# Weights and sums of the longest sorted neighbour lists, shared between VectorE and GpSimd, in a graph kernel on eight cores

## What was changed

The multiply and the sum of the hub's 16-slot rows (part 0) are issued by GpSimd. The other three parts stay on VectorE, each with a multiply that waits for its own list size's last merge, and a sum of its own. `ORDER` is another string throughout: in it the second batch's steps from the last merges on are `bat` 26, `f2 b2`, `bat` 27, `red` 2, `wm` 3, `red` 3, `wz`, `f1`, `f2`, with the scatters of row tiles 6, 7 and 0 among them; the first batch's hub is finished (`wz`, `f1`, `f2`) during the second batch's merges 13 to 22.

```diff
-    "nAAWDAnAnDXDDDADUADDUUUMDDAAWDDADUDTRBDMMBUATDUUUUMWADAADgBBMBBMMBMBRksNUsMsNsMNUUUSsDSSUsDssMUssDsS"
...
-    "OEtOOYpQttqOtQqOttQtOtjYtpQtqtEOqjqEqpqqiqqiYii"
+    "AnAWnDDDADUnDAAADADAMTMDWXDDADABBMDDMDBgDRTDAADDBABMMMBMBBRskNsSWSsNMSsDsMNsSsADSsMsADsDAshDDsSDUssD"
...
+    "qQYtQqtpttQtittOqttiqEtYqtYjYqttOpGOqtEtYqYqOqqOifiYj"
@@ weigh (the plan's)
             for part in range(len(HUB_PARTS)):
                 add("q", "wm", b, blk, part)
-            add("q", "red", b)
+                add("q", "red", b, part)
@@
+        def by_pool(part):
+            return part == 0
+
+        def sorted_by(part):
+            return max(i for i, (size, _, _) in enumerate(HUB_STAGES) if size == HUB_SLOTS[part])
@@ VectorE, weigh
-                    w.wait_ge(v_bat, nth["bat", b, len(HUB_STAGES) - 1] + 1)
-                    w.wait_ge(a_bat, MOVED[b][-1])
+                    stage = sorted_by(i)
+                    w.wait_ge(v_bat, nth["bat", b, stage] + 1)
+                    w.wait_ge(a_bat, MOVED[b][stage])
@@ VectorE
-            def add_up(b):
-
-                w.wait_ge(v_wm, 1 + max(nth["wm", b, "hub", part] for part in range(len(HUB_PARTS))))
-                first = hub_part(b, 0)
-                for part, slots in ((3, 8), (2, 4), (1, 2)):
-                    e.tensor_tensor(first[:, 0:slots, :], first[:, 0:slots, :], first[:, slots:2 * slots, :],
-                                    ALU.add).then_inc(v_in, own.up())
-                    n0, nn, _ = HUB_PARTS[part]
-                    e.tensor_reduce(RED[b][:, n0:n0 + nn], hub_part(b, part).rearrange("p d n -> p n d"), AX, ALU.add)
+            def add_up(b, part):
+
+                w.wait_ge(*weighed(b, "hub", part))
+                v = hub_part(b, part)
+                n0, nn, _ = HUB_PARTS[part]
+                to = RED[b][:, n0:n0 + nn]
+                if part:
+                    e.tensor_reduce(to, v.rearrange("p d n -> p n d"), AX, ALU.add).then_inc(v_red, 1)
+                    return
@@ GpSimd
+            def weigh_hub(b, part):
+
+                v = hub_part(b, part)
+                nn = v.shape[2]
+                at = CO_AT[part]
+                w.wait_ge(*co_made(b, part))
+                stage = sorted_by(part)
+                w.wait_ge(v_bat, nth["bat", b, stage] + 1)
+                w.wait_ge(a_bat, MOVED[b][stage])
+                e.tensor_tensor(v, v, CO[:, at:at + HUB_SLOTS[part] * nn].rearrange("p (d n) -> p d n", n=nn),
+                                ALU.mult).then_inc(o_wm, 1)
+
+            def add_up(b, part):
+
+                w.wait_ge(*weighed(b, "hub", part))
+                v = hub_part(b, part)
+                n0, nn, _ = HUB_PARTS[part]
+                slots = HUB_SLOTS[part] // 2
+                while slots > 1:
+                    e.tensor_tensor(v[:, 0:slots, :], v[:, 0:slots, :], v[:, slots:2 * slots, :], ALU.add).then_inc(
+                        o_in, own.up())
+                    w.wait_ge(o_in, own.n)
+                    slots //= 2
+                e.tensor_tensor(RED[b][:, n0:n0 + nn], v[:, 0, :], v[:, 1, :], ALU.add).then_inc(o_red, 1)
```

More of the change, by code:

```diff
@@ L49 @@
 ORDER = (
-    "nAAWDAnAnDXDDDADUADDUUUMDDAAWDDADUDTRBDMMBUATDUUUUMWADAADgBBMBBMMBMBRksNUsMsNsMNUUUSsDSSUsDssMUssDsS"
-    "SsDLLDsSsDsSDDASDsAAWTDRDDBMDDBhDTDMDFDdFlMFBMdRMmmBBgdVBdBmdFemdBHetNmFFdKKFsmNdFNdKsmdsmemdvKeKkdK"
-    "temtLmmSveKhtslSvsStSsossStssKLsfsLJtQssKssQJpLQtpSJQttptLZZQJtKZQtdtZStdLtdZmtpdmmtQYttdtYtetJtdSdV"
-    "mHemtZKOEtZKtdZmmKdtYEYmveKQmtOKQQmOdKtvKdeYevQqmdpomKKOetpKQtQJOQtJttJtEQQtQtpQttQJtftttEEtGOOJqQtt"
-    "OEtOOYpQttqOtQqOttQtOtjYtpQtqtEOqjqEqpqqiqqiYii"
+    "AnAWnDDDADUnDAAADADAMTMDWXDDADABBMDDMDBgDRTDAADDBABMMMBMBBRskNsSWSsNMSsDsMNsSsADSsMsADsDAshDDsSDUssD"
+    "sSWUUUslDTUSDUBDDRMdBDDdDUDUMdFMTFDFMdUUBFDddgmmBemdFmmBMRBBBeUHFNKKFsNFmddeKmUUkUdKmmdKtvedtetKKmmS"
+    "VmvesNvssKsSstsSoKssstsstsUshtsKLslQQptQJQSQtttZSSZSSZZQtLJqtdtdmpttZZdttJmpdZtmtLtZdtHmQdmeeJttKtVd"
+    "qKEQJEpmvKtmqQKdteKtOKqdLKQtmvtQmepeKLdmqvoKdemmQLdtLqOLEtQqJftOOOEQQpOJOtOYtQQtJKpQtJtQtEJtEOQptQtt"
+    "qQYtQqtpttQtittOqttiqEtYqtYjYqttOpGOqtEtYqYqOqqOifiYj"
 )
@@ L432, in program @@
             sem(n) for n in ("t_empty", "g_empty", "a_abs", "a_hi", "a_kept", "a_cq", "a_slf", "a_bat", "a_co"))
-        v_empty, a_code = sem("v_empty"), sem("a_code")
+        v_empty, a_code, o_wm, o_red = (sem(n) for n in ("v_empty", "a_code", "o_wm", "o_red"))
         (v_pad, v_thin, v_h0, v_h1, v_l, v_rem, v_code, v_lo, v_oh, v_wm, v_red, v_wz, v_nei, v_diag,
@@ L495, in s_left @@
                 return a_co, 1 + sum(1 for s in pl.s_left[:u] if s[0] == "cr")
-            return v_wm, nth[step] + 1
+            return weighed(*step[1:])
         def by_scalar(b, k, ch):
@@ L578, in program, with worked, weighed @@
                  for b in range(B)}
+        def by_pool(part):
+            return part == 0
+        def worked(kind, b, part):
+            own = by_pool(part)
+            done = nth["wm" if kind == "wm" else "red", *((b, "hub", part) if kind == "wm" else (b, part))]
+            sums = [s for s in steps[:] if s[0] == kind and (kind == "red" or s[2] == "hub" or not own)]
+            if kind == "red":
+                count = sum(1 for s in sums if nth[s] <= done and by_pool(s[2]) == own)
+                return (o_red if own else v_red), count
+            count = sum(1 for s in sums if nth[s] <= done and (s[2] == "hub" and by_pool(s[3])) == own)
+            return (o_wm if own else v_wm), count
+        def weighed(*step):
+            if step[1] == "hub" and by_pool(step[2]):
+                return worked("wm", step[0], step[2])
+            n = nth["wm", *step]
+            return v_wm, sum(1 for s in steps[:] if s[0] == "wm" and nth[s] <= n and not (s[2] == "hub" and by_pool(s[3])))
+        def sorted_by(part):
+            return max(i for i, (size, _, _) in enumerate(HUB_STAGES) if size == HUB_SLOTS[part])
         def normed(layer, b):
@@ L868, in add_slots @@
             def add_slots(b, blk, i):
-                w.wait_ge(v_wm, nth["wm", b, blk, i] + 1)
+                w.wait_ge(*weighed(b, blk, i))
                 if i == 0 and m_use:
@@ L1101, in hub_weights @@
                 if b:
-                    w.wait_ge(v_wm, nth["wm", 0, "hub", part] + 1)
+                    w.wait_ge(*weighed(0, "hub", part))
                 e.activation(CO[:, at:at + nd * nn], s_bank(bank["S", b, "hub", i])[:, 0:nd * nn], ACT.Copy).then_inc(a_co, 1)
@@ L1414, in merge @@
                 e.tensor_tensor(b1, a0, a1, ALU.min).then_inc(v_bat, 1)
-            def add_up(b):
-                w.wait_ge(v_wm, 1 + max(nth["wm", b, "hub", part] for part in range(len(HUB_PARTS))))
-                first = hub_part(b, 0)
-                for part, slots in ((3, 8), (2, 4), (1, 2)):
-                    e.tensor_tensor(first[:, 0:slots, :], first[:, 0:slots, :], first[:, slots:2 * slots, :],
-                                    ALU.add).then_inc(v_in, own.up())
-                    n0, nn, _ = HUB_PARTS[part]
-                    e.tensor_reduce(RED[b][:, n0:n0 + nn], hub_part(b, part).rearrange("p d n -> p n d"), AX, ALU.add)
+            def add_up(b, part):
[6 more added lines that the diff above has]
+                    return
+                for slots in (8, 4, 2):
+                    e.tensor_tensor(v[:, 0:slots, :], v[:, 0:slots, :], v[:, slots:2 * slots, :], ALU.add).then_inc(
+                        v_in, own.up())
                     w.wait_ge(v_in, own.n)
-                n0, nn, _ = HUB_PARTS[0]
-                e.tensor_tensor(RED[b][:, n0:n0 + nn], first[:, 0, :], first[:, 1, :], ALU.add).then_inc(v_red, 1)
+                e.tensor_tensor(to, v[:, 0, :], v[:, 1, :], ALU.add).then_inc(v_red, 1)
             def total(b, blk):
@@ L1432, in total @@
                 if blk == "hub":
-                    w.wait_ge(v_red, b + 1)
+                    for part in range(len(HUB_PARTS)):
+                        w.wait_ge(*worked("red", b, part))
                     src = RED[b]
@@ L1567, in vector @@
                     merge(*a)
-                elif kind == "wm":
+                elif kind == "wm" and not (a[1] == "hub" and by_pool(a[2])):
                     weigh(*a)
-                elif kind == "red":
+                elif kind == "red" and not by_pool(a[1]):
                     add_up(*a)
@@ L1699, in gpsimd @@
                     over(*a)
+                elif kind == "wm" and a[1] == "hub" and by_pool(a[2]):
+                    weigh_hub(a[0], a[2])
+                elif kind == "red" and by_pool(a[1]):
+                    add_up(*a)
                 elif kind == "slf":
```

## What the kernel has to compute

```python
# x (16, 1024, 64) f32; adj (16, 1024, 1024) f32 with self-loops, sparse, degree falling with the node's number
# layer 0
h = maximum(layernorm(x), 0)
x = x + (adj / clip(sum(adj, 2), 1)) @ h
# layer 1
h = maximum(layernorm(x), 0)
neigh = (adj > 0) & ~eye
rank = cumsum(neigh, -1) - neigh
nb = neigh.sum(-1)
sk = maximum(where(nb > 10, (nb + 1) // 2, 1), 1)[:, :, None]
rem = neigh & (sk > 1) & (rank % sk == sk - 1) & mask
rem = rem | swapaxes(rem, 1, 2)                  # edges dropped
nd = where(rem, 0, adj_) > 0                     # neighbours left, with the node itself
s = sort(where(nd, h of the neighbours, inf))    # every feature of every node on its own
agg = sum over tau in (0.25, 0.5, 0.75) of w(tau) * linear interpolation of s at tau * (nd.sum(2) - 1)
y = relu((h + agg) @ W1 + b1) @ W2 + b2
x = x + y * mask
```

## Where the time went without the edit

| | |
|---|---|
| time, median of 3 runs | 222.1 us (222.03 to 226.72) |
| profiled execution | 220.97 us, span 219.1 us on core 2, the slowest |
| spans of the eight cores | 218.7, 218.2, 219.1, 216.8, 215.6, 215.5, 215.0, 215.3 us |
| VectorE (DVE) busy | 171.9 us, 78% |
| TensorE (PE) busy | 170.5 us, 78% |
| ScalarE (ACT) busy | 114.7 us, 52% |
| GpSimd (POOL) busy | 56.4 us, 26% |

### Profiler output for the unedited kernel

How to read it: one execution, slowest core, us unless ns; L and a number is a source line. 1 busy time by engine, 2 the same in 40 slices (tenths; PEclk the granted TensorE clock), 3 DMA queues, 4 the chain that set the end, 5 groups by cost and what they waited for, 6 DMA issues and landing times. The chain is left out here.

```text
span 219.1 us, 5048 instructions; the slowest of 8 cores (215.0 to 219.1 us)
## 1 busy us (share of the span) xinstructions
PE 170.5 (78%) x1981; PEld 136.5 (62%) x1981; DVE 171.9 (78%) x462; ACT 114.7 (52%) x225; POOL 56.4 (26%) x83
## 2 busy tenths in 40 slices
PE   0089999999697989997876769899985847971941
PEld 0047889985486979777443569888654635841631
DVE  1676359867461799999899998999999999936970
ACT  2146868103688966857593457378764342303200
POOL 0001016344440093002078201000604000570063
PEclk9999999999999999999999957999999675555755
DMA  4999982025139410001034487000000000000000
GB/s 123 281 331 327 329 262 74 3 81 225 75 118 303 130 52 3 0 4 62 2 123 187 145 220 242 3 6 0 21 0 3 0 3 1 13 26 6 0 18 24
DMA packets 10111, 20.96 MB, mean 96 GB/s; under 512 B 1891, under 2 KB 4579, under 8 KB 10084
## 3 DMA queue, kind: packets, MB, share of 16 engines
q1 hardware_dynamic: 7716, 14.59, 21.9%
q0 software_dynamic: 1792, 5.90, 6.9%
q10 hardware_dynamic: 576, 0.12, 0.3%
HBM read 14.71 MB, written 5.90 MB: 94 GB/s over the span
## 5 line engine op out<-in xcount | busy, mean ns | idle before, releaser
L824 PE MATMUL psG<-AT,HL 128*64 128x256 f16 (+5 forms) x768 | 39.6, 257 | 2.8 <-ACT WORK L1088 1.5
L824 PEld LDWEIGHTS psG<-AT,HL 128*64 128x64 f16 x768 | 35.4, 110 | 5.1 <-issue 2.8
L707 PE MATMUL psT<-UM,NEIT 128*128 128x512 f16 (+3 forms) x128 | 22.8, 328 | 13.6 <-DVE NEIT L1277 11.9
L694 PE MATMUL psL<-H0A,AT 128*128 128x65 f32 x256 | 30.2, 274 | 0.0
L694 PEld LDWEIGHTS psL<-H0A,AT 128*128 128x128 f32 x256 | 29.7, 192 | 0.3
L1666 POOL DMA_INDIRECT out<-FR x16 | 15.7, 982 | 52.3 <-DVE FR L1447 48.6
L1343 DVE TENSOR_SCALAR AT<-POS 128x1024 f16<-128x1024 f16 (+9 forms) x50 | 25.2, 552 | 3.8 <-ACT POS L1027 2.7
L707 PEld LDWEIGHTS psT<-UM,NEIT 128*128 128x128 f16 x128 | 12.7, 108 | 22.6 <-issue 14.4
L1637 POOL DMA_INDIRECT rows<-VR,IDX x16 | 17.5, 1094 | 17.5 <-DVE VR L1314 12.6
L1314 DVE TENSOR_TENSOR VR<-psG,VR 128x512 f16<-128x512 f32 x24 | 16.2, 686 | 6.3 <-PE psG L747 4.7
L1027 ACT ACTIVATE POS<-psT 128x512 f16<-128x512 f16 x32 | 17.0, 605 | 6.2 <-PE psT L757 6.2
(11 more groups left out here) (153 smaller groups left out, 319.4 us busy)
## 6 DMA issues: line engine op xcount, KB each, us to landing
AT<-in_adjt SPq DMA_DIRECT2D x16, 512.0 KB, 12.2
RR<-rows SPq DMA_DIRECT2D x16, 256.0 KB, 4.2
FR<-rows SPq DMA_DIRECT2D x2, 528.0 KB, 6.4
X<-in_x SPq DMA_DIRECT2D x1, 512.0 KB, 5.6
rows<-VR,IDX POOLq DMA_INDIRECT x16, 3.3
out<-FR POOLq DMA_INDIRECT x16
CH<-in_ch SPq DMA_DIRECT2D x1, 128.0 KB, 13.9
CI<-in_ci SPq DMA_DIRECT2D x1, 96.0 KB
```

The source lines that it names most:

```text
L694: m = e.matmul(ps["L"][:, 65 * t:65 * t + 65], AT[:, slot(n), kk, t * P:t * P + P], H0A[:, T * b + 2 * kp + kk, :], start=(kp == kk == t = ...
L707: m = e.matmul(o[:, kk * P:COLS], half(t // 4)[:, at:at + P], UM[:, 0:COLS - kk * P], start=(kk == 0), stop=(kk == 3), skip_group_check=True)
L824: m = e.matmul(o[C * g:C * g + C, at:at + cols], HL[:, hl, b, k, :], OHB[:, n % 2, c0:c0 + cols], start=(k == 0 and hl == 0), stop=(k == T ...
```

## Measured

Slower: a run takes 2.4% more time than it did.

| | before | after |
|---|---|---|
| time, median | 222.06 us (4 runs) | 227.57 us (4 runs, 225.93 to 228.19) |
| ratio of after to before, 95% interval | | 1.024 [1.015, 1.033] |
| profiled execution | 220.97 us, span 219.1 us | 228.19 us, span 226.4 us on core 1 |
| spans of cores 0 to 7, us | 218.7, 218.2, 219.1, 216.8, 215.6, 215.5, 215.0, 215.3 | 217.4, 226.4, 217.6, 221.8, 222.0, 218.1, 223.7, 217.4 |
| median span of the eight | 216.2 us | 219.9 us |

The kernel is slower by 2.4%, where 217.0 us was predicted.

The account below looks back on a forecast made before the run. VectorE was taken to set the pace from about 80 us, with a serial rest after the last merge. 222.1 - 4.6 (work leaving VectorE) - 1.1 (gap) gave about 216.5; 0.5 for merges without filling work made 217.0 us, range 212.5 to 221.5.

Parts of the forecast that it names:

- VectorE sets the pace from about 80 us on: VectorE bounds the kernel from about 80 us: busy 19.66 of the 20 us from 160 to 180.
- 2.3 us per batch, 4.6 us in all, leave VectorE: Part 0's multiply (0.96 us) and four adds (0.58 and 0.8) leave VectorE in each batch; 4.6 us off the time.
- GpSimd has room; even at twice VectorE's time its work is off the path: GpSimd, busy 2.54 and 6.83 us in the last two 20-us stretches, takes 4.6 us per batch without delaying the kernel.
- The 5.7 us behind the last merge fall to about 1.5: From the last merge to the end of `wz`, 5.7 us become about 1.5; the same gain as VectorE's 4.6, not added.
- A quarter of the 4.38 us gap is won: VectorE's 4.38 us wait for ScalarE, seen on the slower die, may go or stay; a quarter counted, 1.1 us.
- The strongest way to no gain is that GpSimd slows VectorE and the order opens waits early on, 5 us or more together, 222.5 us: GpSimd's passes over the same memory slow VectorE, and new waits open in the first 160 us; no chance of its own.
- 0.07 for slower by over 2%: Chance given to the whole kernel getting over 2% slower, beside 0.52 for over 2% faster and 0.41 for within 2%.

## Review

### Why the prediction was wrong

It was to become 217.0 us (212.5 to 221.5) and took 227.57 us against 222.06 before, 1.024 [1.015, 1.033] times as long. GpSimd's part of the work undid the whole forecast gain and made some of the loss; a wait that the new order drew to the front made the rest.

**The main cause: GpSimd's work holds VectorE up.** The multiply and the adds of the 16-slot lists, moved to GpSimd, took from VectorE more than they relieved it of. A `tensor_tensor` of VectorE that falls beside a `tensor_tensor` of GpSimd can be held until that whole instruction is over: a merge of 0.47 us took 2.56 us beside a multiply of 1.82 us. Ten instructions of 4.6 us together left VectorE, and the sum of its durations still went up, from 201.2 to 202.3 us (median of the cores), so it lost 5.7 us. In busy time, which counts overlapping ends once, the ten are 3.3 us and it rose from 171.7 to 173.4 us, so it lost 5.0. Doing that GpSimd work in the kernel before, with nothing else changed, made it 1.021 [1.013, 1.029] times as long, 4.6 us, and VectorE's unchanged instructions 5.1 us longer in busy time, 5.5 in the sum. The Trainium skill, "SBUF — State Buffer", section "SBUF: two separate sides", tells of this: the port pair that VectorE and GpSimd share is "an **exclusive lock**, not a bandwidth split", and a VectorE operation with two inputs in SBUF and a GpSimd operation that reads SBUF take turns by whole instructions. The trace agrees: 2.56 us is the merge's own 0.47 plus 2.1, about one GpSimd multiply. This is why the forecast gain didn't come: with GpSimd's part kept and the wait told of next taken out, the kernel took 1.002 [0.997, 1.007] times as long as before, where 0.98 was forecast.

**The second cause: a wait drawn to the front.** The new order puts a neighbour step ahead of the first layernorm step, and ScalarE's program waits for the mask and the constants at the first step that isn't that layernorm. So its first square stood behind data that it doesn't use, by 1.1 us at the median of the cores (0.5 to 2.8). It began at 11.0 to 14.3 us in place of 7.3 to 10.1; the rest of that comes of `x` being loaded and worked on behind the adjacency's first block, and stays when the wait is moved back (9.9 to 12.4). With only this wait moved back the changed kernel took 1.002 [0.997, 1.007] in place of 1.024 and 1.028 (two measurements); with GpSimd's part already given back, moving it took 1.007 [1.000, 1.014] to 0.997 [0.992, 1.001]. Each of these is against the kernel before on its own chip, and the kernels with the wait and without it didn't run on the same one. That the wait costs time is shown by them; how 1 us at the start becomes 1.0 to 2.6% at the end isn't.

Together the two account for the whole loss: with both undone the ratio is 0.997, with neither, on the same chip, 1.028. Their shares can't be told finely. By the ratios the wait alone costs about 1.0% (0.997 to 1.007) and GpSimd's part alone, in the new order, about 0.5% (0.997 to 1.002), but both together 3.1%, with an interval of 1.5% to either side on the measurement of both. By the quotients of the medians (0.994, 1.015, 1.003 and 1.023) they simply add up, 2.1% for the wait and 0.9% for GpSimd's part. So of the loss against the kernel before the wait is likely the larger half, and that the two make each other worse isn't shown. One run doesn't fit this well: with the old order up to 119 us, so with an early square, and GpSimd's part kept, the kernel still took 1.018 [1.009, 1.027]; the two orders meet there at a place where neither was made for the other, and what that costs wasn't measured.

Step by step, as the prediction had it:

- **VectorE sets the pace from about 80 us on**: held in the main (from 180 to 200 us it is busy 14.2 of 20 us, and waits for ScalarE). Of its 5.1 us of hindrance in the kernel before with the extra work on GpSimd, most (4.6 by the ratio, 3.5 by the medians) was seen in the time.
- **2.3 us per batch, 4.6 us in all, leave VectorE**: the instructions left, the time did not. This is the term that failed: −4.6 us forecast, +1.1 us measured in the sum of VectorE's durations, +1.7 us in its busy time.
- **GpSimd has room; even at twice VectorE's time its work is off the path**: its length was forecast well, 4.7 us in the first batch (1.93 for the multiply, 2.42 and 0.32 for the adds) against VectorE's 2.3. That its own chain is off the path was true and beside the point. Room on an engine says nothing of what its work does to its neighbour.
- **The 5.7 us behind the last merge fall to about 1.5**: held, 1.3 us. And as the prediction said, that is no gain of its own: with both costs undone, this order is worth 0.3%, no more than its error.
- **A quarter of the 4.38 us gap is won**: not won. On the slowest core two gaps, 4.6 us together, stand where one of 4.38 us stood, VectorE waiting for ScalarE each time (core 1, the kernel after):

```profile
187.99 0.73 DVE L1440 TENSOR_TENSOR AT<-AT 128x552 f32<-128x552 f32 x1 [2.18 <-ACT AT L1148]
```
```profile
203.58 0.97 DVE L1440 TENSOR_TENSOR AT<-AT 128x264 f32<-128x264 f32 x1 [2.43 <-ACT AT L1148]
```

- **The strongest way to no gain is that GpSimd slows VectorE and the order opens waits early on, 5 us or more together, 222.5 us**: both happened. The sentence allowed them 5 us or more together and reckoned with 5; GpSimd's hindrance of VectorE alone was 5 to 6 us, and the early wait added 2 us or more (1.0 to 2.6% of 224). The route was named and given too small a size, and 0.07 for slower by over 2% was too little.

**TensorE's clock** explains the slowest core of the profiled execution; the kernel is slower without that too. There the granted clock was 1.2 GHz from 18.4 to 28.6 us, and 32 matmuls took 7.04 us against 3.74 on core 7 (TensorE on cores 1 and 7):

```profile
18.90 7.04 PE L720 MATMUL psL<-H0A,AT 128*128 128x65 f32 x32
```
```profile
17.10 3.74 PE L720 MATMUL psL<-H0A,AT 128*128 128x65 f32 x32
```

When the change was measured again on another chip, the one execution with a trace had no such fall in the first 50 us, and took 226.68 us against 224.46. The three others, 228.92 to 231.89 us, have no trace, so the fall stays open as a way in which a late first square makes some executions longer still. The mean granted clock of all executions is lower in the change (0.875 and 0.877) than in the kernel before (0.883 and 0.882); but it is 0.877 in the kernel with both costs undone too, which isn't slower.

### What to carry to other kernels

Price work that is moved to GpSimd twice: by its own length, and by what it takes from VectorE while it runs. In this kernel 9 us of elementwise work on GpSimd took 5.7 us of instruction time from a VectorE that was full with two-input operations, more than the 4.6 us that it relieved it of. Such a cost shows as longer instructions, not as gaps, so compare the same instruction's duration and the busy time of the same work, not the idle time. And when one string orders every engine's steps, look at waits that a loop does once, at the first step of some kind: a new order can draw them ahead of work that never needed them.

### What was not expected of the hardware

- **The price followed GpSimd's instruction, not the victim's size, in the two merges compared.** In the kernel after, 308 elements waited 2.1 us (0.47 to 2.56); in the kernel before with the extra work on GpSimd, 64 elements waited 1.9 us (0.26 to 2.12), each for about one GpSimd multiply (1.82 and 1.47 us). By the profile's starts both merges began 0.4 to 0.5 us ahead of the multiply that held them up. The Trainium skill, "SBUF — State Buffer", section "SBUF: two separate sides", lets the first to start go through. Starts on GpSimd are rough in the profile, so who was first isn't known.
- **A late copy on one die.** In the traces of the kernels before and after, ScalarE's copy of the summed weights starts long after TensorE's last matmul into them on cores 0 to 3. Core 2, TensorE and then ScalarE, the kernel before:

```profile
191.77 1.30 PE L845 MATMUL psS<-CH,COEF 128*64 128x32 f16 x24
```
```profile
198.36 0.49 ACT L1103 ACTIVATE CO<-psS 128x384 f32<-128x384 f32 x1 [6.64 <-remote]
```

Core 5 of the other die, the same kernel:

```profile
192.89 0.49 ACT L1103 ACTIVATE CO<-psS 128x384 f32<-128x384 f32 x1 [1.39 <-PE psS L845]
```

The matmuls end at 193.07 on core 2 and the copy begins 5.3 us later; on core 5 it follows their end at 192.85 by 0.04 us. Cores 0 to 3 have 5.4, 1.4, 5.3 and 5.6 us here, cores 4 to 7 all 0.04. This is what stood behind VectorE's gap of 4.38 us in the kernel before (core 2, from 194.7 us on), and behind the two gaps after. It doesn't belong to die 0: in all six traces of the experiments, taken on two chips, cores 4 to 7 have it and cores 0 to 3 don't; with the extra work on GpSimd in the kernel before they have 5.4, 1.4, 5.3 and 5.6 us once more. What releases the copy so late is open.
